# A gate's SiLU and its product move from the first phase of a two-phase kernel to the second

### What does this kernel compute?

```python
def block(x):                                 # x: 2 x 4096 x 512, f32
    u = layernorm(x)
    z, xBC, dt = split(u @ in_proj_w.T)       # z: 1024 columns
    xBC = silu(conv4(xBC) + conv_b); xs, B, C = split(xBC)
    dt = softplus(dt + dt_bias)
    y = ssd(xs, dt, -exp(A_log), B, C) + xs * D
    y = y * silu(z)                           # the gate
    y = y * rsqrt(mean(y * y) + EPS) * norm_w
    x = x + y @ out_proj_w.T
    n = layernorm(x)
    h = bitlinear(n, w_fc) + gate * (n @ v.T @ fast_b.T @ u.T)
    return x + bitlinear(relu(h) ** 2, w_proj)
```

### What does the change do?

Phase one no longer computes `silu(z)` or multiplies y by it: it stores the y before the gate, and z as projected, into a second DRAM buffer. Phase two loads both, applies SiLU to z on ScalarE (`open_gate`) and multiplies on VectorE (`gate_y`); the y transposes and the mean square now wait for that product. The loads of z go into one buffer, those of y into two as before. The normalised input of the feed-forward part, `xn`, loses its own buffer and is written over the y of the unit, whose transposes are done by then.

```diff
...
-        zs_ready = sig("zs_ready", 1)
+        z_stored = [sig(f"z_stored{b}", 8) for b in range(2)]
         cb_ps = sig("cb_ps", CH)
         cbm_ready = sig("cbm_ready", CH)
...
         xdd_ready = sig("xdd_ready", CH)
         xd_ready = sig("xd_ready", CH)
-        y_skip = sig("y_skip", CH)
         y_ready = sig("y_ready", CH)
         y_stored = [sig(f"y_stored{c}", 16) for c in range(CH)]
         yg_v = yg.rearrange("b (i c p) d -> b i c p d", c=CH, p=P)
+        zg_v = zg.rearrange("b (i c p) d -> b i p c d", c=CH, p=P)
...
                     wait(sp, y_ready, u, c + 1)
                     sp.dma_start(yg_v[u.b, u.it, c], y[:, c, :]).then_inc(y_stored[c].sem, 16)
+
+                def store_z(u):
+                    wait(sp, z_copied, u, CH * G2)
+                    sp.dma_start(zg_v[u.b, u.it], zs[:, u.b]).then_inc(z_stored[u.b].sem, 16)
                 def spread_rows(u):
...
                 def step(u):
                     load(u.ahead(2))
+                    store_z(u)
                     store(u, 0)
                     spread_rows(u.ahead(1))
...
                 for c in range(CH):
                     sp.wait_ge(y_stored[c].sem, 16 * UNITS)
+                for b in range(2):
+                    sp.wait_ge(z_stored[b].sem, 16 * ITERS)
             @block.gpsimd
...
                             wait(pool, x_tok_ready, u, PAIRS)
-                        wait(pool, y_skip, u, c)
+                        wait(pool, y_ready, u, c)
                         pool.tensor_tensor(
                             xd[:, :].rearrange("p (h d) -> p h d", d=HD),
...
                     wait(act, z_ps, u, i + 1)
-                    wait(act, y_ready, u.back(2), CH)
+                    if not (isinstance(u.it, int) and u.it == 0):
+                        act.wait_ge(z_stored[u.b].sem, u.it * 16)
                     act.activation(zs[:, u.b, c, g * 512:(g + 1) * 512], x_bank(u, ("z", i))[:, :],
                                    ACT.Copy).then_inc(z_copied.sem, 1)
-
-                def silu_z(u):
-                    wait(act, z_copied, u, CH * G2)
-                    act.activation(zs[:, u.b], zs[:, u.b], ACT.Silu).then_inc(zs_ready.sem, 1)
                 def decay_exp(u, c, q):
...
                         silu_x(n, 2)
                         raw_copy(n, 4)
-                    silu_z(u)
                     if more:
                         silu_x(n, 3)
...
                     wait(dve, xd_ready, u, c + 1)
                     wait(dve, y_intra, u, G2 * c + 2)
-                    dve.tensor_tensor(y[:, c, :], y[:, c, :], xd[:, :], ALU.add).then_inc(y_skip.sem, 1)
-                    wait(dve, y_skip, u, c + 1)
-                    if c == 0:
-                        wait(dve, zs_ready, u, 1)
-                    dve.tensor_tensor(y[:, c, :], y[:, c, :], zs[:, u.b, c, :], ALU.mult
-                                      ).then_inc(y_ready.sem, 1)
+                    dve.tensor_tensor(y[:, c, :], y[:, c, :], xd[:, :], ALU.add).then_inc(y_ready.sem, 1)
                 def step(u):
...
-def phase2(nc, x, yg, norm_w, w_out, w_fc, w_proj, u_t, v_lr, fast_bt, gate, ident_d, out):
+def phase2(nc, x, yg, zg, norm_w, w_out, w_fc, w_proj, u_t, v_lr, fast_bt, gate, ident_d, out):
     with ExitStack() as ctx:
         def sb(name, shape, dt=F32):
...
         r_lo = sb("r_lo", [P, MF, TOK], F32R)
         y_in = sb("y_in", [P, 2, CH, DI])
+        z_in = sb("z_in", [P, CH, DI])
         x1 = sb("x1", [P, 2, CH, DM])
         yT_hi = sb("yT_hi", [P, MI, TOK], F32R)
         yT_lo = sb("yT_lo", [P, MI, TOK], F32R)
-        xn = sb("xn2", [P, CH, DM])
         xnT_hi = sb("x2T_hi", [P, KD, TOK], F32R)
         xnT_lo = sb("x2T_lo", [P, KD, TOK], F32R)
...
         y_loaded = [sig(f"y_loaded{s}", 8) for s in range(2)]
+        z_loaded = [sig(f"z_loaded{s}", 8) for s in range(2)]
+        z_open = sig("z_open", 1)
+        y_gated = sig("y_gated", CH)
         xr_loaded = [sig(f"xr_loaded{s}", 8) for s in range(2)]
         stored = [sig(f"stored{c}", 16) for c in range(CH)]
...
         x_v = x.rearrange("b (i s c p) d -> (b i) s p c d", s=2, c=CH, p=P)
         y_v = yg.rearrange("b (i s c p) d -> (b i) s p c d", s=2, c=CH, p=P)
+        z_v = zg.rearrange("b (i s c p) d -> (b i) s p c d", s=2, c=CH, p=P)
         out_v = out.rearrange("b (i s c p) d -> (b i) s c p d", s=2, c=CH, p=P)
...
                         return
-                    wait(sp, yT_ps, u.back(2), 4)
+                    wait(sp, xT_ps, u.back(2), CH)
                     wait(sp, rms_step, u.back(2), 4)
                     sp.dma_start(y_in[:, u.b], y_v[u.it, u.b]).then_inc(y_loaded[u.b].sem, 16)
+                    wait(sp, y_gated, u.back(1), CH)
+                    sp.dma_start(z_in[:, :, :], z_v[u.it, u.b]).then_inc(z_loaded[u.b].sem, 16)
                 def load_x(u):
...
                 def transpose_y(u, i):
                     if i == 0:
-                        pe.wait_ge(y_loaded[u.b].sem, (u.it + 1) * 16)
+                        wait(pe, y_gated, u, CH)
                     if i < 2:
...
                     wait(pe, yT_lo_ready, u, 3 + c)
                     for k in range(KD):
-                        ins = pe.transpose(ps_t[c][:, k * P:(k + 1) * P], xn[:, c, k * P:(k + 1) * P],
+                        ins = pe.transpose(ps_t[c][:, k * P:(k + 1) * P],
+                                           y_in[:, u.b, 0, c * DM + k * P:c * DM + (k + 1) * P],
                                            ident[:, :])
                     ins.then_inc(xT_ps.sem, 1)
...
                                    ACT.Copy).then_inc(xT_hi_ready.sem, 1)
+                def open_gate(u):
+                    if not u.exists():
+                        return
+                    act.wait_ge(z_loaded[u.b].sem, (u.it + 1) * 16)
+                    act.activation(z_in[:, :, :], z_in[:, :, :], ACT.Silu).then_inc(z_open.sem, 1)
+
                 def squared_relu(u, i):
                     wait(act, up_ps, u, i + 1)
...
                         for c in range(CH):
                             x_high(n, c)
+                    open_gate(n.ahead(1))
                 u0 = Unit(0, 0)
+                open_gate(u0)
                 for i in range(4):
                     y_high(u0, i)
                 for c in range(CH):
                     x_high(u0, c)
+                open_gate(u0.ahead(1))
                 over_units(act, step)
             @block.vector
             def _(dve):
+                def gate_y(u):
+                    if not u.exists():
+                        return
+                    dve.wait_ge(y_loaded[u.b].sem, (u.it + 1) * 16)
+                    wait(dve, z_open, u, 1)
+                    for c in range(CH):
+                        dve.tensor_tensor(y_in[:, u.b, c, :], y_in[:, u.b, c, :], z_in[:, c, :], ALU.mult
+                                          ).then_inc(y_gated.sem, 1)
+
                 def mean_square(u):
                     b = u.b
-                    dve.wait_ge(y_loaded[b].sem, (u.it + 1) * 16)
+                    wait(dve, y_gated, u, CH)
                     for c in range(CH):
                         for g in range(2):
...
                     wait(dve, xT_ps, u.back(1), CH)
                     for c in range(CH):
-                        dve.tensor_scalar(xn[:, c, :], x1[:, b, c, :], mv[:, b, c, 0:1],
+                        dve.tensor_scalar(y_in[:, b, 0, c * DM:(c + 1) * DM], x1[:, b, c, :], mv[:, b, c, 0:1],
                                           rstd[:, b, c:c + 1], ALU.subtract, ALU.mult
                                           ).then_inc(xn_ready.sem, 1)
...
                             x_low(n, c)
                         split_low_rank(n)
+                    gate_y(n.ahead(1))
                     output(u, 1)
...
                 u0 = Unit(0, 0)
+                gate_y(u0)
                 for i in range(4):
                     y_low(u0, i)
...
                     x_low(u0, c)
                 split_low_rank(u0)
+                gate_y(u0.ahead(1))
                 ternary_proj(2)
                 ternary_proj(3)
...
+    zg = nc.dram_tensor("gate_in_dram", [BATCH, SEQ, DI], F32, kind="Internal").ap()
```

More of the change, by code:

```diff
@@ L127, in inverse_root, with phase1 @@
     pool.tensor_tensor(out, out, power_t, ALU.pow).then_inc(ready.sem, 1)
-def phase1(nc, x, w_in, conv_w, conv_b, dt_bias, a_log, d_skip, ident_d, tri_d, acs_d, yg):
+def phase1(nc, x, w_in, conv_w, conv_b, dt_bias, a_log, d_skip, ident_d, tri_d, acs_d, yg, zg):
     with ExitStack() as ctx:
@@ L1702 @@
     phase1(nc, d["x"], d["w_in"], d["conv_w"], d["conv_b"], d["dt_bias"], d["a_log"], d["d_skip"],
-           d["ident"], d["tri"], acs, yg)
-    phase2(nc, d["x"], yg, d["norm_w"], d["w_out"], d["w_fc"], d["w_proj"], d["u_t"], d["v_lr"],
+           d["ident"], d["tri"], acs, yg, zg)
+    phase2(nc, d["x"], yg, zg, d["norm_w"], d["w_out"], d["w_fc"], d["w_proj"], d["u_t"], d["v_lr"],
```

### What does the profiler show before the change?

How to read it: one execution, slowest core, us unless ns; L and a number is a source line. 1 busy time by engine, 2 the same in 40 slices (tenths; PEclk the granted TensorE clock), 3 DMA queues, 4 the chain that set the end, 5 groups by cost and what they waited for, 6 DMA issues and landing times. The chain is left out here.

```text
span 3100.8 us, 54184 instructions
## 1 busy us (share of the span) xinstructions
PE 3018.5 (97%) x18908; PEld 2608.5 (84%) x18908; DVE 2214.0 (71%) x4141; ACT 1725.9 (56%) x3519; POOL 300.3 (10%) x260
## 2 busy tenths in 40 slices
PE   8999999999999999999679999999999999999999
PEld 7888888888888888888458988988988988988988
DVE  6999999999999999999675555545545545545544
ACT  5888788887888878878622332322323323323323
POOL 0111111111111111111000000000000000000000
PEclk8999999999999999999789999999999999999999
DMA  3122212212212221221510110110110110110110
GB/s 112 69 76 96 93 51 96 96 55 89 96 55 89 96 71 73 96 87 56 187 55 31 52 54 30 51 54 30 51 54 28 53 54 27 54 49 33 54 40 15
DMA packets 64913, 201.91 MB, mean 65 GB/s; under 512 B 9600, under 2 KB 11008, under 8 KB 56080
## 3 DMA queue, kind: packets, MB, share of 16 engines
q1 hardware_dynamic: 64800, 200.74, 18.1%
HBM read 149.86 MB, written 50.86 MB: 65 GB/s over the span
## 5 line engine op out<-in xcount | busy, mean ns | idle before, releaser
L1431 PE MATMUL q<-x2T_hi,fc 128*128 128x256 f32 x2048 | 519.0, 287 | 2.3 <-ACT r L1499 1.3
L1432 PE MATMUL q<-x2T_lo,fc 128*128 128x256 f32 x2048 | 508.1, 282 | 0.0
L1443 PE MATMUL q<-proj,r_hi 128*128 128x512 f32 x1024 | 408.6, 399 | 0.0
L1443 PE MATMUL q<-proj,r_lo 128*128 128x512 f32 x1024 | 404.3, 395 | 0.0
L858 DVE SCALAR_TENSOR_TENSOR acc<-raw,cw,acc 128x256 f32<-128x256 f32 x960 | 393.3, 480 | 3.4 <-ACT acc L654 3.4
L109 PE MATMUL ps_x<-xnT_hi,w_hi 128*128 128x256 f32 x1280 | 390.4, 305 | 1.5 <-DVE xnT_lo L802 1.5
L1431 PEld LDWEIGHTS q<-x2T_hi,fc 128*128 128x128 f32 x2048 | 388.3, 190 | 3.0 <-ACT r L1499 1.6
L1432 PEld LDWEIGHTS q<-x2T_lo,fc 128*128 128x128 f32 x2048 | 388.7, 190 | 0.0
L109 PE MATMUL ps_x<-xnT_hi,w_lo 128*128 128x256 f32 x1280 | 362.5, 283 | 0.0
L695 ACT ACTIVATE e_buf<-e_buf,cum 128x128 f32<-128x128 f32 x1024 | 325.6, 393 | 66.2 <-DMA e_buf<-acs_dram 66.2
L109 PE MATMUL ps_x<-xnT_lo,w_hi 128*128 128x256 f32 x1280 | 362.3, 283 | 0.0
(11 more groups left out here) (188 smaller groups left out, 6444.7 us busy)
## 6 DMA issues: line engine op xcount, KB each, us to landing
e_buf<-acs_dram SPq DMA_DIRECT2D x64, 1024.0 KB, 5.8
gated_dram<-y SPq DMA_DIRECT2D x64, 512.0 KB, 2.6
y_in<-gated_dram SPq DMA_DIRECT2D x32, 1024.0 KB, 6.1
x_in<-x_dram SPq DMA_DIRECT2D x32, 512.0 KB, 4.8
x<-x_dram SPq DMA_DIRECT2D x32, 512.0 KB, 3.7
out_dram<-o_buf SPq DMA_DIRECT2D x64, 256.0 KB, 2.0
fc_src<-w_fc_dram SPq DMA_DIRECT2D x4, 1024.0 KB, 7.8
proj_src<-w_proj_dram SPq DMA_DIRECT2D x4, 1024.0 KB, 16.1
```

What stands on the lines that cost most here:

```text
L1431: pe.matmul(dst, w, xnT_hi[:, k, :], start=(k == 0), stop=False)
L1432: pe.matmul(dst, w, xnT_lo[:, k, :], start=False, stop=False)
L1443: ins = pe.matmul(ps_d[c][:, :], t[:, f, c * P:(c + 1) * P], proj[:, f, :], start=(f == 0 and t is r_hi), stop=(f == MF - 1 and t is r_lo))
```

### What were the times without the change?

| what | value |
|---|---|
| median of 3 runs | 3101.79 us (3098.9 to 3103.32) |
| profiled execution: own time, span | 3102.59 us, 3100.8 us |
| busy share PE, DVE, ACT, POOL | 97%, 71%, 56%, 10% |
| 1 MB load of y in phase two, issue to landing (median) | 6.1 us |
| 512 KB store of y in phase one, issue to landing (median) | 2.6 us |

### Faster or slower?

The kernel now needs 1.2% more time.

The changed kernel takes 3138.94 us (median of 4 runs, 3132.69 to 3142.61) against 3100.35 us; the ratio is 1.0116, 95% interval 1.0104 to 1.0128. It is 38.6 us slower, outside the range of 3097 to 3130 us; the profiled execution has a span of 3137.5 us against 3100.8 us.

What follows compares the result with a forecast made beforehand. TensorE was taken to bound phase one, with VectorE close behind, and to be busy throughout phase two. The terms -17 - 2 + 22 + 11 gave +14 us, 3115 us, range 3097 to 3130.

Steps and rivals of the forecast that it cites:

- the gain of 19 us in phase one: Phase one: taking two multiplies and a SiLU out per unit was to save 17 us, plus 2 us at its tail.
- The step boundaries: Phase two: two multiplies between low-rank split and y transposes stall TensorE 0.74 us at each of 30 boundaries, +22 us.
- The start of phase two: Before phase two's first transposes and last weights: later z load, SiLU 1.9, multiplies 2.45, another 2.45 on VectorE, +11 us.
- The term of 17 us: Phase one: 2.45 us per unit freed on VectorE should end nearly all TensorE's named waits, -17 us.
- the 2 us at the phase's tail: At the tail of phase one: a saving, put at -2 us.
- The strongest rival: Phase one: freed VectorE time gives back twice 17 us or more, about 3093 us; faster by over 0.2% had chance 0.14.
- The store of z: Phase one: the added 1 MB store per unit should hide.

### Why was the prediction wrong?

The forecast was +14 us, as -17 and -2 in phase one, +22 at the step boundaries of phase two and +11 at its start. Measured were 38.6 us; 36.7 us by the profiles: +6.5, +21.7 and +8.5. So the kernel got slower by the two losses that had been forecast, and the miss is the gain of 19 us in phase one, which did not come.

**The step boundaries: right.** Moving the two multiplies between the low-rank split and the y transposes was forecast to stall TensorE 0.74 us at each of 30 boundaries (the forecast's own two times, 1847.68 and 1848.40 us, give 0.72). The step went from 46.81 to 47.53 us, 0.72 us, 21.7 us in all. With the SiLU and the multiplies moved to a place earlier in the step where VectorE stood idle, the step was 46.80 us and the kernel took 3110.4 us instead of 3138.9. This stall is the largest part of the loss, and it comes from the place of the work, not from its amount or from the added load.

**The start of phase two: right in kind, a little too large.** Forecast +11 us, measured +8.5: the load of z landed about 2.5 us later than the load of y alone did (7.96 us after the first issue instead of 5.44), not 4; SiLU took 1.92 us and the two multiplies 2.37 us, as forecast. Of another 2.4 us on VectorE before the last weights, about 1.5 us came through.

**Phase one: wrong, and it decides the miss.** The failing step was that the 2.45 us freed on VectorE per unit lie "ahead of the work that releases TensorE" and so end its waits. The work lies ahead, but something stands between: the turn of phase one's loop, whose body holds two units of 256 tokens. There VectorE stood 3.36 us waiting for nothing that the profile's groups name, and this gap has an end rather than a length: at each turn VectorE goes on 1.5 to 1.8 us behind the end of an 8 KB packet on the DMA queue named `instruction`, and with the bulk loads of that moment issued ahead of it the packet came late. The gap ended 8.7 us after the first of two 1 MB loads of `e_buf` (a chunk's cumulative sums spread over all partitions) was issued. With the gate's last multiply gone, VectorE came to the turn 1.2 us earlier and stood 5.18 us, because the packet started 3.1 us after its last work instead of 1.3. TensorE's wait behind the turn stayed at 0.9 us per turn, and waits for the mask were added.

The proof is the load. With the second of the two 1 MB `e_buf` loads issued behind the turn instead of ahead of it, the gap was 1.95 us with the gate moved and 2.01 us with the gate in place; the changed kernel fell from 3138.9 to 3100.2 us and the kernel before from 3100.8 to 3080.6 us. Only then did the freed VectorE time pay: phase one came out 13.8 us shorter with the gate moved out than with it, of the 19 us that had been forecast.

The prediction also read the 17 us of TensorE idle time as spread over the phase. It was not: units without a turn had none (45.20 us, all busy), so 2.45 us of VectorE time were worth 0.1 us there. The row that would have told it, 43.6 us of idle time put down to "issue" ahead of VectorE's first instruction, 13 times 3.36 us, was in the list of groups of the kernel before. Of the 53.9 us that the multiplies had taken in 22 units (400 to 1400 us), 33 us became waits of VectorE for ScalarE's work on `e_buf` (34.7 against 1.4 us) and 20 us went into the turns (56.9 against 37.1 us).

The term of 17 us was the whole idle time, where the wait that was named came to 10.4 us in 1000, some 14 us in the phase; the 2 us at the phase's tail had no row, and 1.1 us came (from phase one's last load of x to phase two's first load of y it is 178.56 us instead of 179.71). Nor were 17 us the most to be had, as the prediction said: with the gate moved out and the load moved, phase two's first load was issued 34.1 us earlier than in the kernel before (1539.56 against 1573.63 us), as a TensorE that counts as busy in this profile is not one at its peak. The strongest rival, that the freed time gives back twice the 17 us or more and ends at about 3093 us (exactly twice would give 3098 by the same sum), did not come with the gate moved alone.

**The store of z: hidden in the changed kernel, as forecast.** Without it the changed kernel took 3134.3 us, within the runs of the change with it (3132.69 to 3142.61), and the gap stayed at 5.25 us. The same megabyte per unit added to the kernel before cost 30 us, with a second wait of VectorE inside the body, 1.41 us behind each turn. There too a packet of the queue `instruction` ends shortly before VectorE goes on; it starts 3.7 us behind the gap with the store and 1.2 us without; in the changed kernel the store delays that packet as well (3.3 against 1.2 us), but VectorE's waits for it come to 1.0 us in all.

So the measured outcome, 38.6 us slower, is a stall of 0.72 us at each step boundary of phase two (21.7 us) and a longer start (8.5 us), with nothing against them, since the gain of phase one was lost at the turn of its loop. Phase one came out 6.5 us longer instead, some 4 us of it, by the estimate below, through the lowered clock.

### What carries over to other kernels?

Before time freed on an engine is counted, look at where in the loop the waiter waits: if its idle time sits only in the units with a turn, what ends the turn's gap must be known, and a gap that ends with a transfer swallows whatever is freed ahead of it. Look through the groups for idle time put down to "issue" on the first instruction of a body, look for packets of the instruction queue in it, and try bulk loads behind the turn instead of ahead of it. Work moved to another stage is priced by the slack at its new place: 2.4 us into a slot of 1.8 us cost 0.7 us a step, and into a slot where the engine stood idle 3.1 us nothing.

### What did the runs show of the hardware?

A turn of this loop cost VectorE 2.0 us with one 1 MB load issued ahead of it, 3.36 us with two, and 4.4 to 6.3 us (mean 5.18) when it came 1.2 us earlier behind the same two. At each turn it went on 1.5 to 1.8 us after a packet of 8 KB on the queue named `instruction` had ended; the packet started 0.1 us ahead of the end of VectorE's work before the turn, 1.3 us after it and 3.1 us after it in the three cases. The Trainium skill ("Runtime: NRT & Kernel Launch", section "Instruction fetch mechanics") says that a taken branch to a place outside the loaded window has to fetch its target by DMA before the engine goes on. The traces agree: every gap at a turn has such a packet in it or just ahead of it, and ends behind it; that the packet is VectorE's is inferred from the times. Away from a turn such a packet cost nothing in the kernel before, and 1.41 us behind each turn with 1 MB per unit stored in addition.

TensorE's granted clock fell in some units with a turn, after TensorE had waited for VectorE (0.98 us in the kernel before, 0.7 to 1.4 us in the changed one); other units had waits of 0.98 us without a fall. In the changed kernel three of 13 such units were at a mean of 0.93, 0.93 and 0.96 (a part of the unit at 1.2 GHz instead of 2.4) and took 49.57, 49.97 and 48.06 us, against a median of 46.69 us for those at 1.00; in the kernel before three were at 0.96, with 47.35 to 47.45 us against 46.27. By an estimate from these numbers about 7.5 us of the changed kernel's phase one and 3.4 us of the one before are the clock's, which would be some 4 us of the 6.5 us that phase one lost. In the two kernels with the load behind the turn, no unit was below 1.00, and their runs lie closer together.
